# ViT tower on one core: paired-head transposes and a reordered V in three attention loops, one-hot matmuls in place of scattered row sorting

## The diff under test

In the attention loops two heads lie side by side under one transpose, so there are 6 transposes of 128 columns a tile instead of 12 of 64, and one copy takes them to SBUF. A transposed head then lies in rows 0 to 63 or 64 to 127, and V is stored to match: 64 tokens of an image in either half of the partitions, with half of the heads in each. Its projection therefore uses 64 tokens as weights at a time. The transposes have two banks and the outputs two of their own (the first attention), or the outputs share one of them with the transposes (the second). The probabilities have three or four buffers and the scores run three tiles ahead. The causal mask is applied with two instructions over all heads in place of six. In the third attention the product with V rides in the same matmul as the product of the probabilities (80 columns instead of 64), with a GpSimd copy that puts V beside them. All output copies are ScalarE's, but for the scaled one of the third attention.

In `dispatch` the indirect scatters, the table in DRAM and its load are gone. VectorE builds from each row's place a one-hot of its partition and a one-hot of its column times the token number and the score, and 32 (two choices) or 16 (one choice) fp32 matmuls add them up into the sorted table in PSUM.

```diff
-SLOTS = [4 * g + j for j in range(4) for g in range(3)]
+SLOTS = [4 * ((2 * i + e) % 3) + (2 * i + e) // 3 for e in range(2) for i in range(6)]
...
-    halves = 2 if cols > 512 else 1
-    half = cols // halves
+    cols = V.shape[3]
+    halves = 2 if 2 * cols > 512 else 1
+    images = 2 // halves
     table, pairs = turn if turn else (None, [(g, g + 1) for g in range(0, G, 2)])
...
                             last = nc.tensor.matmul(ps[n % 8][:], w[:, c, g * P:(g + 1) * P],
                                                     R.xnT[:, c, b * BLK:(b + 1) * BLK],
                                                     start=(c == 0), stop=(c == KC - 1))
-                        else:
-                            t, q = divmod(n - nT, halves)
-                            last = nc.tensor.matmul(ps[n % 8][:, 0:half], R.xnT[:, c, t * P:(t + 1) * P],
-                                                    wv[:, c, q * half:(q + 1) * half],
-                                                    start=(c == 0), stop=(c == KC - 1))
+                    else:
+                        t, q = divmod(n - nT, halves)
+                        for i in range(images):
+                            lo = t * P + (q + i) * SEQ
+                            for e in range(2):
+                                for c in range(KC):
+                                    last = nc.tensor.matmul(ps[n % 8][64 * e:64 * e + 64, i * cols:(i + 1) * cols],
+                                                            R.xnT[:, c, lo:lo + SEQ], wv[:, c, e * cols:(e + 1) * cols],
+                                                            start=(c == 0), stop=(c == KC - 1), skip_group_check=True)
                     last.then_inc(s.mm, 1)
 
             @block.scalar
...
+                    src = ps[(nT + n) % 8][:, 0:images * cols].rearrange("p (b n) -> p b n", b=images)
                     if bT is None:
                         nc.vector.tensor_copy(dst, src).then_inc(s.v, 1)
                     else:
...
-    hpg = P // vw
+    NP = 3 if keep is None else 4
+    width = SEQ + (vw if keep is not None else 0)
     with Mem(nc, tag) as m:
-        pr = m.sb("pr", [P, 2, 12, SEQ])
-        pt = m.sb("pt", [P, 12, SEQ])
+        pr = m.sb("pr", [P, NP, 12, SEQ])
...
         pS = m.ps("S", [P, 4, 512])
-        pT = m.ps("T", [P, 3, 512])
-        pX = m.ps("X", [P, 512])
+        pT = m.ps("T", [P, 2, 512])
+        pX = m.ps("X", [P, 2, 512])
         Sv = pS[:, :, 0:3 * SEQ]
...
                 def turn(t):
                     pe.wait_ge(s.pn, t + 1)
-                    if t >= 1:
-                        pe.wait_ge(s.oA, t)
-                        pe.wait_ge(s.oV, t)
-                    for sl in range(12):
-                        last = nc.tensor.transpose(pT[0:SEQ, sl // 4, (sl % 4) * P:(sl % 4 + 1) * P],
-                                                   pr[:, t % 2, sl], R.ident[:])
+                    if t >= 1 and keep is not None:
+                        pe.wait_ge(s.g, t)
+                    elif t >= 1 and vw == SEQ:
+                        pe.wait_ge(s.oT, t)
+                    for i in range(6):
+                        last = nc.tensor.transpose(pT[:, i // 3, (i % 3) * P:(i % 3 + 1) * P],
+                                                   pr[:, t % NP, 2 * i:2 * i + 2].rearrange("p a k -> p (a k)"), R.ident[:])
                     last.then_inc(s.t, 1)
 
                 def apply(t):
                     pe.wait_ge(s.eA, t + 1)
+                    if t >= 1:
+                        pe.wait_ge(s.oX, t)
+                    for b in range(2):
+                        for i in range(6):
+                            for e in range(2):
+                                at = slice(64 * e, 64 * e + 64)
+                                if vw == SEQ:
+                                    out = (pX, pT)[b][at, e, i * SEQ:(i + 1) * SEQ]
+                                else:
+                                    o = 64 * e + vw * (i % 2)
+                                    col = (i // 2) * P + b * SEQ
+                                    out = pX[o:o + vw, e, col:col + SEQ]
+                                last = nc.tensor.matmul(out, V[at, t, b, i * vw:(i + 1) * vw], pt[at, 2 * i + b],
+                                                        start=True, stop=True, skip_group_check=True)
+                    last.then_inc(s.pv, 1)
+
+                def square(t):
+                    pe.wait_ge(s.eA, t + 1)
+                    for q in range(2):
+                        last = nc.tensor.matmul(pT[:, q, 0:half], half_ones[:],
+                                                pr[:, t % NP, 6 * q:6 * q + 6].rearrange("p a b -> p (a b)"), start=True, stop=True)
+                    last.then_inc(s.sums, 1)
+                    pe.wait_ge(s.vc, t + 1)
+                    if t >= 1:
+                        pe.wait_ge(s.oX, t)
+                    for i in range(6):
+                        for e, b in ((0, 0), (1, 1), (0, 1), (1, 0)):
+                            at = slice(64 * e, 64 * e + 64)
+                            last = nc.tensor.matmul(pX[64 * b:64 * b + 64, e, i * width:(i + 1) * width],
+                                                    pt[at, 2 * i + b, 0:SEQ], pt[at, 2 * i + b], start=True, stop=True,
+                                                    skip_group_check=True)
+                    last.then_inc(s.pv, 1)
+
+                for t in range(3):
+                    scores(t)
+                for t in range(TILES):
+                    if t + 3 < TILES:
+                        scores(t + 3)
+                    turn(t)
                     if keep is None:
-                        for b in range(2):
-                            if b == 1:
-                                pe.wait_ge(s.pv0, t + 1)
-                            for sl, h in enumerate(SLOTS):
-                                o = (h % hpg) * vw
-                                last = nc.tensor.matmul(
-                                    pT[o:o + vw, b, (h // hpg) * SEQ:(h // hpg + 1) * SEQ],
-                                    V[64 * b:64 * b + 64, t, h * vw:(h + 1) * vw],
-                                    pt[64 * b:64 * b + 64, sl], start=True, stop=True)
-                            last.then_inc(s.pv0 if b == 0 else s.pv, 1)
+                        apply(t)
                     else:
-                        for q in range(2):
-                            last = nc.tensor.matmul((pT[:, 2], pX[:])[q][:, 0:6 * SEQ], half_ones[:],
-                                                    pr[:, t % 2, 6 * q:6 * q + 6].rearrange("p a b -> p (a b)"), start=True, stop=True)
-                        last.then_inc(s.pe1, 1)
-
-
-                        for k in range(12):
-                            for b in range(2):
-                                sl = (k + 6 * b) % 12
-                                last = nc.tensor.matmul(
-                                    pT[64 * b:64 * b + 64, sl // 6, (sl % 6) * SEQ:(sl % 6 + 1) * SEQ],
-                                    pt[64 * b:64 * b + 64, sl], pt[64 * b:64 * b + 64, sl], start=True, stop=True)
-                        last.then_inc(s.pv0, 1)
-                        pe.wait_ge(s.pv0, t + 1)
-                        pe.wait_ge(s.g, t + 1)
-                        for b in range(2):
-                            bank = (pT[:, 2], pX[:])[b]
-                            for sl, h in enumerate(SLOTS):
-                                last = nc.tensor.matmul(bank[64 * b:64 * b + 64, sl * vw:(sl + 1) * vw],
-                                                        pt[64 * b:64 * b + 64, sl],
-                                                        V[64 * b:64 * b + 64, t, h * vw:(h + 1) * vw],
-                                                        start=True, stop=True)
-                        last.then_inc(s.pv, 1)
-
-                scores(0)
-                scores(1)
...
-                    apply(t)
+                        square(t)
 
             @block.vector
             def _(dve):
                 own = Own(dve, s.v)
                 if causal is not None:
                     dve.wait_ge(s.tri, 16)
+
                 def probs(t):
-                    p = pr[:, t % 2]
+                    p = pr[:, t % NP]
                     dve.wait_ge(s.s, t + 1)
-                    if t >= 2:
-                        dve.wait_ge(s.t if keep is None else s.pe1, t - 1)
+                    if t >= NP:
+                        dve.wait_ge(s.t if keep is None else s.sums, t - NP + 1)
                     if causal is None:
-                        own.link(nc.vector.tensor_reduce(mx[:], Sv.rearrange("p j (g k) -> p j g k", g=3), AX.X, ALU.max))
-                        nc.vector.tensor_tensor(p.rearrange("p (j g) k -> p j g k", j=4),
-                                                Sv.rearrange("p j (g k) -> p j g k", g=3),
```

(202 more changed lines are left out.)

85 lines of the change are left out of this document (43 added, 42 removed).

## What the kernel has to compute

```python
def _L0_attn_ref(...):              # heads of 16
    attn = jax.nn.softmax(jnp.einsum('bhnd,bhmd->bhnm', q, k) * scale, axis=-1)
    out = jnp.einsum('bhnm,bhmd->bhnd', attn, v)
...
def _L0_ffn_ref(...):               # 8 experts, each token goes to two
    topk_vals, topk_idx = jax.lax.top_k(router_logits, TOP_K)
...
def _L1_attn_ref(...):              # heads of 64, rotary, causal
    scores = jnp.einsum('bqhd,bkhd->bhqk', Q, K) / math.sqrt(D_HEAD)
    z = jnp.where(tril[None, None], scores, 0.0)
    z = jnp.where(z == 0.0, -jnp.inf, z)
    probs = jax.nn.softmax(z, axis=-1)
    o = jnp.einsum('bhqk,bkhd->bqhd', probs, V)
...
def _L2_attn_ref(...):              # heads of 16, 64 landmarks = the 64 tokens
    out = jnp.matmul(jnp.matmul(kernel_1, _iterative_inv(kernel_2)), jnp.matmul(kernel_3, v))
...
def _L3_ffn_ref(...):               # 8 experts, each token goes to one
    max_ind = jnp.argmax(route, axis=2).reshape(-1)
...
h = h + _L0_attn_ref(_layernorm(h, axis=-1), ...)      # and so on through L0 to L3
```

## Where the time went without the edit

| | |
|---|---|
| time, median of 3 runs | 3559.86 us (3558.5 to 3566.82) |
| the profiled execution's own time | 3560.41 us |
| its span | 3558.6 us |
| TensorE matmul busy | 2793.8 us (79%) |
| TensorE weight load busy | 1952.8 us (55%) |
| VectorE busy | 1822.5 us (51%) |
| GpSimd busy | 1185.1 us (33%) |
| ScalarE busy | 1069.3 us (30%) |
| mean granted TensorE clock | 0.855 |

### Its profile

The page is one execution under the profiler, slowest core; times in us unless marked ns, Lnnn a source line. Parts: engine busy times, 40 slices in busy tenths (PEclk is TensorE's granted clock), DMA queues, the critical chain, the costliest instruction groups (busy, mean ns, idle before and its releaser), DMA issues. The chain is left out here.

```text
span 3558.6 us, 64585 instructions
## 1 busy us (share of the span) xinstructions
PE 2793.8 (79%) x24854; PEld 1952.8 (55%) x24854; DVE 1822.5 (51%) x3479; ACT 1069.3 (30%) x1765; POOL 1185.1 (33%) x979
## 2 busy tenths in 40 slices
PE   5777299688678879958789997778887788766396
PEld 5456289645564569945679994633323233323395
DVE  6364200165732442223657761217988899896122
ACT  2232034200212101122333322125455555543021
POOL 3000445351001113300036650004655566564253
PEclk9867599898776669979999998778889999998598
DMA  5000166410001025510000003001111111110364
GB/s 131 13 2 6 45 156 167 118 25 1 2 9 53 0 76 148 148 46 1 2 3 5 4 8 85 4 13 42 42 41 40 42 45 42 42 44 13 78 157 125
DMA packets 103179, 180.01 MB, mean 51 GB/s; under 512 B 27302, under 2 KB 66906, under 8 KB 99514
## 3 DMA queue, kind: packets, MB, share of 16 engines
q1 hardware_dynamic: 79914, 154.72, 15.6%
q0 software_dynamic: 23040, 22.09, 3.3%
HBM read 153.37 MB, written 23.48 MB: 50 GB/s over the span
## 5 line engine op out<-in xcount | busy, mean ns | idle before, releaser
L2205 POOL TENSOR_TENSOR ms_H<-ms_H,ms_Cs 128x512 f32<-128x512 f32 x384 | 487.7, 1299 | 380.5 <-DVE ms_H L2405 380.5
L2277 PE MATMUL ms_y<-ms_H,ident 128*128 128x512 f32 x768 | 407.1, 644 | 101.6 <-POOL ms_H L2205 91.8
L2342 ACT ACTIVATE ms_dA<-ms_dt,ms_A 128x504 f32<-128x504 f32 x384 | 266.1, 710 | 220.1 <-DVE ms_H L2405 216.5
L2277 PEld LDWEIGHTS ms_y<-ms_H,ident 128*128 128x128 f32 x768 | 135.7, 196 | 353.6 <-POOL ms_H L2205 281.0
L2405 DVE TENSOR_TENSOR_SCAN ms_H<-ms_dA,ms_x 128x512 f32<-128x512 f32 x256 | 296.9, 1200 | 16.0 <-ACT ms_dA L2342 15.8
L1134 POOL TENSOR_TENSOR nw_T<-nw_N,nw_i 128x384 f32<-128x384 f32 x192 | 188.6, 1014 | 101.2 <-DVE nw_N L1248 94.4
L2399 DVE TENSOR_TENSOR ms_x<-ms_w,ms_du 128x512 f32<-128x512 f32 x256 | 163.7, 685 | 49.8 <-PE ms_w L2243 47.9
L1381 PE MATMUL f1e_u<-f1e_xT,f1e_wu 96*128 96x256 f32 x768 | 170.8, 383 | 0.9 <-ACT f1e_xT L1407 0.9
L1381 PEld LDWEIGHTS f1e_u<-f1e_xT,f1e_wu 96*128 96x128 f32 x768 | 147.1, 192 | 21.0 <-issue 1.3
L2405 DVE TENSOR_TENSOR_SCAN ms_H<-ms_dA,ms_w 128x512 f32<-128x512 f32 x128 | 152.5, 1192 | 0.0
L1207 ACT ACTIVATE nw_Q<-nw_p 128x384 f32<-128x384 f32 x192 | 94.4, 492 | 185.5 <-PE nw_p L1153 185.5
(11 more groups left out here) (475 smaller groups left out, 5351.1 us busy)
## 6 DMA issues: line engine op xcount, KB each, us to landing
ms_Cs<-ms_C SPq DMA_DIRECT2D x128, 256.0 KB, 3.2
f1e_wu<-in_f_up SPq DMA_DIRECT2D x16, 1152.0 KB, 7.4
f0e_wu<-in_f_up SPq DMA_DIRECT2D x24, 576.0 KB, 4.0
f0e_wd<-in_f_down SPq DMA_DIRECT2D x24, 576.0 KB, 5.6
f3e_wu<-in_f_up SPq DMA_DIRECT2D x16, 768.0 KB, 5.4
f1e_wd<-in_f_down SPq DMA_DIRECT2D x16, 576.0 KB, 8.4
tok_xt<-in_x SPq DMA_DIRECT2D x16, 480.0 KB, 4.2
f3e_wd<-in_f_down SPq DMA_DIRECT2D x16, 384.0 KB, 5.8
```

The source lines that it names most:

```text
L2205: nc.gpsimd.tensor_tensor(H[:, q % RD], H[:, q % RD], Cs[:, n % RC], ALU.mult).then_inc(s.hc, 1)
L2277: nc.tensor.matmul(py[c][:], R.ident[:], H[:, (n * DC + c) % RD], start=False, stop=(n == NS - 1)).then_inc(s.yy, 1)
L2342: nc.scalar.activation(seqs(dA[:, q % RA])[:, :, 1:], seqs(dts[:, b, c])[:, :, 1:], ACT.Exp, scale=A[:, c, n:n + 1]).then_inc(s.ea, 1)
```

## Timing with the edit

The edit saved 4.4% of the run time.

The kernel after takes 3403.6 us (median of 4 runs, 3401.09 to 3408.83) against 3563.1 us for the kernel before on the same chip: 159.5 us less. The ratio is 0.9555, with a 95% interval of 0.9536 to 0.9574. The forecast was 3430 us in a range of 3380 to 3485.

What follows compares the result with a forecast made beforehand. The prediction took the loops to be bound by a ring of waits between engines, not one engine. Its terms, -27 - 47 - 43 - 28 - 16 + 31 = -130 us, gave 3430 us, range 3380 to 3485.

Steps and rivals of the forecast that it cites:

- The ring, not an engine, bounds the loops: Attention loops: transposes wait for the last tile's output copy, products for ScalarE's copies, VectorE for the scores behind them.
- The first loop -27, the second -47 us: First two attention loops: 7.0 to 5.3 us a tile, -27 us; 9.8 to about 6.9, -47 us.
- The third loop -43 us: Third attention loop: matmuls merged, sums still in the ring with two VectorE passes; 10.0 to about 7.3 us a tile.
- V's projections +31 us: V projections: doubled matmul count costs +41 (second) and +21 (first), half of it taken; nothing for the third: +31 us.
- The sorts -28 and -16 us: Sorts: some 20 us remain of the first's 48.0 us table wait, -28 us; the second has half the scatters, -16.
- the other four terms: Forecast terms for the first loop (-27 us), second loop (-47), first sort (-28) and second sort (-16).

## Review

### Why the prediction was right, and which terms were off

The main cause of the measured 159.5 us is that the three attention loops became 103.2 us shorter in sum (480.7 to 377.5), chiefly in two ways. A tile has less work in its ring of waits, in which each engine's step on a tile waits for another engine's; and TensorE does the next scores ahead of the transposes, not behind them. With the transposes made twice and copied by two instructions the kernel took 66.9 us more; with the scores back behind the transposes 59.9 more; with both 120.6 more, and the loops were then at 495.5 us, above the 480.7 of the kernel before. The rest is the two sorts (46.0 us) and the third V projection (10.6). These are stretches of profiled executions, 151.6 us apart in all, with 8.2 us lost in small pieces elsewhere. How the work splits into transposes and copies was not tried, nor was the new order on VectorE and ScalarE taken back.

- **The ring, not an engine, bounds the loops.** Right. No engine was busy throughout in the kernel before: TensorE for 95 of 125 us in the first loop, VectorE for 115 and TensorE for 116 of 178 in the second. Both the work in the ring and its order moved the time, and a fourth buffer of probabilities took another 10.6 us off the first loop.
- **The first loop -27, the second -47 us.** Measured -26.6 and -47.8: the numbers are nearer than the reasoning, which is luck in part. The prediction took the first from the halved transposes and the single copy. The runs show that as one of two parts: putting the work back cost 20.7 us there and 11.0 in the second loop, putting the order back 16.2 and 40.2. The second loop was won by order: VectorE's wait for the scores was 1.8 us with them ahead of the transposes and 55.5 us behind. The prediction named VectorE's wait for the scores in its ring but put no price on it, and credited the second loop's gain to less mask work, fewer copies and the transposes. The mask was not tried alone; with work and order put back and the short mask kept, the second loop took 190.8 us, more than the 178.2 before. The forecast of 5.3 us a tile in the first loop met the mean of 5.3 only because two steps of 2.1 us at the end are in it; a tile in between took 5.77.
- **The third loop -43 us.** The step that was mis-sized: it lost 28.8. The estimate of 7.3 us a tile made no allowance for the granted clock, which fell there from 0.95 to 0.65. One tile that ran at 1.00 throughout took 6.9 us, those at about 0.6 took 8.3 to 8.9. With TensorE's waits filled by matmuls that nothing reads, the loop's clock was 0.88 and its time 130.3 us, which is -47.5. Some 6 us of this are within the spread of the same loop between runs (149.0 and 142.6). The Trainium skill ("TensorE: Matmul & The Clock Gate", Part 1) says that the default state is throttled and that activity releases it; these runs agree, at 0.65 without the fillers and 0.88 with them. Which of the removed matmuls held the clock up is open: the loop went from 2582 to 1716 matmul instructions in the trace, and with the 96 of the halved transposes put back the clock was only 0.70. Nor are work and order the whole gain here. At a clock of 1.00 a tile took 10.24 us before, 8.35 with both put back and 6.9 in the kernel after, so 1.9 of the 3.4 us come from what was left in place: the product with V merged into the other one, the buffers, and the order on VectorE and ScalarE.
- **V's projections +31 us.** The other step that was mis-sized, by 41.6 us: they cost -10.6. The prediction took half of the doubled stream as hidden; all of it is. The second projection's 256 matmuls of 384 columns took 41.6 us when the two halves went to different halves of the output rows and 82.8 when both went to the same one. The evidence that the prediction took for overlap was stronger than it read it: it set the 45 ns of a small product against 54 ns, but the 45 were measured at a granted clock of 0.67 and the 54 came from a projection at 1.00; at 0.67 they would be about 80 (an estimate, 54/0.67). The Trainium skill ("TensorEngine Tiling (Array Packing)", Key Properties) states that tiles operate independently and that different tiles can load weights and multiply in parallel; here the two halves, which are such tiles of TensorE's array, did so although both read the same 96 rows of activations and came in runs of four instructions. The third projection, which the prediction left at no change, also lost half its columns with the padding: 20.8 to 10.8 us.
- **The sorts -28 and -16 us.** Measured -29.2 and -16.8. The first sort's 64 matmul instructions took 10.6 us where 8 were estimated, at a granted clock of 0.68 after TensorE had idled for 12.2 us, and VectorE's passes 9.7 us.

The two errors, 41.6 us one way and 14.2 the other, leave 27.4, and the other four terms together gave 2.4 us more than forecast: 29.8 by the stages. The medians beat the forecast decrease of 130 us by 29.5, the profiled executions by 21.6, since the rest of the kernel was 8.2 us longer in the latter. That the errors had opposite signs brought the total nearer to the forecast than the terms were.

### What to carry to other kernels

When the loop is a ring of engines, ask two questions of every piece in it: how long is it, and what could run in its place while another engine works. Here each answer was worth 60 to 67 us, and the second cost no instruction. After work is taken from TensorE, read the granted clock of that stretch again: the third loop kept only 29 of some 47 us, as its clock fell from 0.95 to 0.65. And compare two kernels of such a loop by tiles at the same clock: the third loop took 177.7 us with the transposes and copies put back and 177.8 in the kernel before, yet at clocks of 0.70 and 0.95. When an operand must be laid out in two halves of the partitions, let the matmuls of the two halves write to different halves of the output rows in turn: the doubled instruction count was then free.

### What the runs showed that was not expected

- Doing more made TensorE's busy time shorter. With 112 matmul instructions added to the first loop its busy time fell from 64.7 to 59.2 us, in the third with 111 more from 104.6 to 95.9, since the granted clock rose from 0.55 and 0.65 to 0.90 and 0.88.
- The clock also moved between runs with the same loop: the third loop took 149.0 us at 0.65 in the kernel after and 142.6 at 0.72 in the run that changed only V's projection. A few microseconds in such a loop are therefore no evidence of anything else.
- In the second loop the clock hardly mattered: with the fillers it rose from 0.76 to 0.88, and the loop went only from 130.4 to 128.4 us.
- The overlap of the two halves was complete, not partial: 41.6 against 82.8 us, 21.1 against 41.8 and 10.8 against 21.3.
- The third buffer was not enough in the first loop: a fourth took its time from 98.1 to 87.5 us, at one changed number.
